# A fused model on one core: softmax division moved onto the exponentials, and score rings of three and four banks

## The chip, the cores and the metric

The kernel runs on one core of a Trainium2 chip. The metric is device time in microseconds (us). Five engines work beside each other, each through its own queue of instructions: TensorE (PE in the profile; its weight loads are PEld), VectorE (DVE), ScalarE (ACT), GpSimd (POOL) and SyncE. They meet at semaphores. TensorE writes to PSUM, which has eight banks of 512 fp32 columns a partition; VectorE and ScalarE read them.

## What is computed

```python
def reference(x, ...):                    # x: (4, 512, 128), fp32
    x = x + attn_a(layernorm(x), ...)     # 16 heads of 8
    x = x + ffn(layernorm(x), ...)        # mixing with the token before
    x = x + attn_b(layernorm(x), ...)     # 16 heads of 64, causal
    x = x + ffn(layernorm(x), ...)
    return x

def attn_b(inputs, Wqkv_w, Wqkv_b, Wo_w, Wo_b, ghost):
    Q, K, V = split(inputs @ Wqkv_w.T + Wqkv_b)
    scores = Q @ K.T / sqrt(64) + causal_mask
    m = max(scores, axis=-1)
    z = exp(scores - m)
    S = z / (sum(z, axis=-1) + ghost)     # ghost: one value a head
    return (S @ V) @ Wo_w.T + Wo_b
```

## The kernel before

All four batches' activations stay in SBUF. Matrix products of weights are made of three passes with high and low parts of both operands (`three_passes`, L326). The stages follow one another on TensorE: loading, the first attention (16.8 to 213.8 us of the profile), its end together with the first mixing layer (to 285.9), the second attention (to 645.3 up to the scores of the last pair), a tail, and the last batch's mixing. Each engine's program is written out by hand; what it does, and in what order, is the order of the calls.

**First attention** (`attention_a`). 16 steps `s` of four heads; batch `s // 4`, group `g = s % 4`. A step has eight segments; each makes two score tiles N of 128x512 (L640), which VectorE reduces to row maxima (L805), and two turned score tiles T (L647), of which ScalarE takes exponentials (L926). Two segments make a stretch, between and behind which stand other items: the output turn O of step s-3 (with the value projection V at g=1 and the output product W at g=3), the maxima M, the projections K and Q of step s+2, and the product of the exponentials with V (L670). PSUM banks are given out by two running numbers. `N_AT` counts score tiles, O, V and W, in a ring of banks 0 to 3 that VectorE frees; `T_AT` counts T, K, Q, M and a few others, in a ring of banks 4 to 6 that ScalarE frees. Bank 7 takes the product with V.

**Second attention** (`attention_b`). 32 pairs of heads, eight a batch: a step `p` of batch `b` for each. In step p TensorE makes the scores of pair p in four parts (`scores`, L1147, i = 0 to 3, of 128, 256, 384 and 512 columns, banks 0 to 3), and between them projects Q and K of pair p+1 (`project`, bank 7), turns the exponentials of pair p-1 so that keys lie on partitions (`turn(a, u)`, L1173, 20 transposes in six units, banks 4 and 5) and multiplies those of pair p-2 with the values (`times_values`, L1195, bank 6). VectorE takes maxima (L1345), ScalarE exponentials with their sums (L1496); `high` (L1485, ScalarE) and `low` (L1331, VectorE) split a projection; `copy_turned` (L1353 on VectorE, L1503 on ScalarE) takes turned units out of PSUM. In steps 0, 1, 3 and 4 the values are projected (L329 to L331), in step 2 the previous batch's output product is made (L1219); in step 7 (`ahead`) the next batch's layernorm is turned and its first Q and K made.

The division of the softmax is done on the product, and for that the reciprocals are brought to its layout. VectorE forms them in step p+1 (`reciprocals`, L1360 and L1364); GpSimd spreads them over 512 columns (`widen`, L1586, into `inv_wide`); TensorE turns these (`turn_reciprocals`, L1181, bank 7); ScalarE copies them to SBUF (`reciprocal_rows`, L1508, into `inv_chan`); VectorE multiplies the product in bank 6 with them (`finish`, L1371, into `out_at(p)`). Since bank 7 serves the projections too, `project` of Q waits for ScalarE's copy (`inv_sb`), and `turn_reciprocals` for the `low` of K.

In the tail the last pair's turns and products stand between the mixing (`Mixing`, L378, L382, L370) of batches 0 to 2 and the last output products.

## Time and profile before

| what | us |
|---|---|
| median of three runs | 702.71 (701.0 to 702.76) |
| the profiled execution | 702.63 |
| its span | 700.8 |
| first attention, steady part, 42.11 to 213.77 | 171.66 |
| second attention, batch 0, 285.86 to 369.85 | 83.99 |
| second attention, batch 1, 369.85 to 465.50 | 95.65 |
| second attention, batch 2, 465.50 to 561.16 | 95.66 |
| second attention, batch 3 up to its last step, 561.16 to 645.32 | 84.16 |
| last step of pairs and tail, 645.32 to 682.85 | 37.53 |
| last batch's mixing, 682.85 to 700.85 | 18.00 |

A batch is counted from the start of one of its first score products to that of the next batch's. In the rows further below a timeline row gives the start, the length, the engine, the line, the operation with its tiles, and a count; in square brackets stands the idle time just before it and what ended it. Matmuls are pipelined and their ends modelled, so the distance between two starts says more than a length. In a table by stage the columns are the length, then busy time and number of instructions for PE, PEld, DVE, ACT and POOL, the granted TensorE clock as a share of full speed, the DMA engines' busy share and GB/s.

### The profile page before, as it was taken

Reading aid. Unit: us, or ns where it says so; the run is one execution under the profiler, and the core shown is the slowest. Engines: PE = TensorE matmul, PEld = TensorE weight load, DVE = VectorE, ACT = ScalarE, POOL = GpSimd, SP = SyncE. Lnnn points to the kernel's source line nnn. Section 1 sums busy time; section 2 is a strip of 40 time slices with the busy share of each in tenths; the row PEclk is TensorE's granted clock in tenths of the full one; section 3 lists DMA queues with packets and bytes.
Section 4 is the critical chain, followed back from the end, with each engine's and each line's share of the span. In section 5 each row is a group of like instructions: output and inputs, shape, how many; then the busy total and the mean of one; then the engine's idle time right before and its main releaser. Section 6 shows DMA issues by size and latency. Waiting matters only on the chain. (4 is left out here: it accounts for less than half of the span.)

```text
span 700.8 us, 12261 instructions
## 1 busy us (share of the span) xinstructions
PE 648.9 (93%) x4160; PEld 380.3 (54%) x4160; DVE 519.0 (74%) x1397; ACT 425.1 (61%) x1037; POOL 170.7 (24%) x198
## 2 busy tenths in 40 slices
PE   3999999999999875799999999999999999999894
PEld 2544444444443434456656676656766566766573
DVE  4888878888888444587887857877577877588764
ACT  2178778878787642466666645766466666457431
POOL 5567684364420202010111000111001111001300
PEclk9589999999999987899999999999999999999996
DMA  8000000000000000000000000000000000000011
GB/s 260 19 1 2 1 1 2 1 0 1 1 1 1 1 0 1 0 1 1 1 1 1 2 1 1 1 1 1 1 2 1 1 1 1 1 1 1 0 31 31
DMA packets 8206, 6.70 MB, mean 10 GB/s; under 512 B 1233, under 2 KB 7633, under 8 KB 8017
## 3 DMA queue, kind: packets, MB, share of 16 engines
q1 hardware_dynamic: 7568, 5.85, 2.6%
q8 instruction: 34, 0.56, 0.3%
q14 instruction: 28, 0.22, 0.1%
q10 hardware_dynamic: 576, 0.07, 0.1%
HBM read 4.87 MB, written 1.05 MB: 8 GB/s over the span
## 5 line engine op out<-in xcount | busy, mean ns | idle before, releaser
L1496 ACT ACTIVATE probs<-ps,neg_max_b 128x128 f32<-128x128 f32 (+3 forms) x256 | 132.6, 525 | 99.6 <-DVE neg_max_b L1345 99.1
L805 DVE TENSOR_REDUCE neg_max<-ps 128x1 f32<-128x512 f32 x256 | 161.5, 684 | 31.4 <-PE ps L640 30.4
L926 ACT ACTIVATE probs<-ps 128x512 f32<-128x512 f32 x256 | 138.7, 602 | 43.6 <-PE ps L647 43.5
L1345 DVE CUSTOM_DVE_ANT_0 ps<-ps,causal_mask 128x128 f32<-128x128 f32 (+3 forms) x256 | 120.7, 513 | 27.8 <-PE ps L1147 27.7
L1586 POOL TENSOR_TENSOR inv_wide<-inv_b,zero 128x512 f32<-128x512 f32 x32 | 33.2, 1039 | 315.7 <-PE ps L1181 295.1
L1147 PE MATMUL ps<-stack 64*128 64x128 f32 (+3 forms) x768 | 94.7, 353 | 1.8 <-DVE stack L1331 1.8
L1173 PE MATMUL ps<-ident,probs 128*128 128x128 f32 x640 | 94.6, 279 | 1.2 <-ACT probs L1503 0.6
L1173 PEld LDWEIGHTS ps<-ident,probs 128*128 128x128 f32 x640 | 71.2, 141 | 40.1 <-ACT probs L1503 23.5
L647 PE MATMUL ps<-q_stack,stack 32*128 32x512 f32 x256 | 87.4, 507 | 3.5 <-ACT probs L926 2.3
L1195 PE MATMUL ps<-probs,v_b 128*64 128x256 f32 (+3 forms) x512 | 89.9, 451 | 0.0
L1147 PEld LDWEIGHTS ps<-stack 64*128 64x128 f32 x768 | 58.1, 187 | 46.5 <-issue 29.3
L640 PE MATMUL ps<-stack,q_stack 32*128 32x512 f32 x256 | 73.1, 529 | 2.4 <-DVE q_stack L849 1.5
L1353 DVE COPY probs<-ps 128x384 f32<-128x384 f32 x128 | 70.5, 551 | 3.3 <-PE ps L1173 2.5
L670 PE MATMUL ps<-probs,v_a 128*32 128x512 f32 x512 | 71.5, 632 | 0.2
L1331 DVE SCALAR_TENSOR_TENSOR stack<-ps,bqkb,stack 128x512 fp32r<-128x512 f32 x64 | 47.9, 749 | 28.9 <-ACT stack L1485 28.9
L640 PEld LDWEIGHTS ps<-stack,q_stack 32*128 32x128 f32 x256 | 29.3, 194 | 70.1 <-DVE neg_max L805 42.9
L1496 ACT ACTIVATION_READ_ACCUMULATOR probs<-ps,neg_max_b 128x1 f32 x256 | 51.5, 201 | 0.0
L1503 ACT ACTIVATE probs<-ps 128x512 f32<-128x512 f32 x64 | 38.3, 599 | 17.6 <-PE ps L1173 17.5
L1485 ACT ACTIVATE stack<-ps,bqkb 128x512 fp32r<-128x512 f32 x64 | 43.9, 686 | 6.8 <-PE ps L331 6.3
L647 PEld LDWEIGHTS ps<-q_stack,stack 32*128 32x128 f32 x256 | 34.1, 186 | 22.8 <-ACT probs L926 18.0
L1195 PEld LDWEIGHTS ps<-probs,v_b 128*64 128x64 f32 x512 | 28.3, 135 | 19.9 <-issue 11.2
L322 PE MATMUL ps<-ident,xn 128*128 128x128 f32 x64 | 14.5, 336 | 25.1 <-DVE xn L302 19.8
(136 smaller groups left out, 918.3 us busy)
## 6 DMA issues: line engine op xcount, KB each, us to landing
v_b<-in_wb SPq DMA_DIRECT2D x1, 1536.0 KB, 8.1
x_res<-in_x SPq DMA_DIRECT2D x4, 256.0 KB, 4.6
out<-x_res SPq DMA_DIRECT2D x4, 256.0 KB, 2.3
bvb<-in_bvb SPq DMA_DIRECT2D x1, 512.0 KB, 6.7
wob<-in_wob SPq DMA_DIRECT2D x1, 512.0 KB, 8.0
probs<-in_wka SPq DMA_DIRECT2D x1, 256.0 KB, 3.5
probs<-in_wqa SPq DMA_DIRECT2D x1, 256.0 KB, 3.7
ident<-in_ident ACTq DMA_DIRECT2D x1, 64.0 KB, 2.9
```

The lines of the kernel that those rows point to most:

```text
L640: pe.matmul(n_slot("N", s, i, a), q_stack(s)[r, qt * P:(qt + 1) * P], k_stack(s)[r, :], start=True, stop=True).then_inc(c.n_ps, 1)
L647: pe.matmul(t_slot("T", n, a), k_stack(g)[r, kt * P:(kt + 1) * P], q_turned(g)[r, :], start=True, stop=True).then_inc(c.t_ps, 1)
L670: mm = pe.matmul(ps[BLK * j:BLK * (j + 1), 7, :], c.v_a[:, b % 2, kt, GROUP * (g % GROUPS) + j, :], probs(j, kt), start=(kt == 0), stop=(k ...
L805: dve.tensor_reduce(c.neg_max[:, s % 2, j + a, qt:qt + 1], ps[:, n_bank(("N", s, i, a)), :], AX_X, ALU.max, negate=True).then_inc(c.n_free, 1)
L926: act.activation(probs(j + a, kt), ps[:, t_bank(("T", n, a)), :], ACT.Exp, scale=SCALE_A)\
L1147: mm = pe.matmul(ps[:, 2 * (i % 2) + a, 0:w], part(p, q_part)[rows, q], part(p, k_part)[rows, 0:w], start=(q_part, k_part) == (0, 2), stop ...
L1173: mm = pe.transpose(ps[:, unit_bank(a, u), col:col + P], p_at(p, a)[:, at:at + P], c.ident[:])
L1195: mm = pe.matmul(ps[HD_B * a:HD_B * (a + 1), 6, kt * P:S], c.v_b[:, kt, h * HD_B:(h + 1) * HD_B], pt_at(p, a)[:, COL_AT[kt]:COL_AT[kt] + w ...
L1331: dve.scalar_tensor_tensor(out=part(p, 2 * which + 1), in0=ps[:, bank, :], scalar=c.bqkb[:, which, p % PAIRS:p % PAIRS + 1], in1=part(p, 2 ...
L1345: dve.tensor_tensor_reduce(out=s, in0=s, in1=c.causal_mask[:, S - w:S], scale=-1.0, scalar=FLOAT_MAX, op0=ALU.add, op1=ALU.min, accum_out= ...
L1353: dve.tensor_copy(pt_at(p, a)[:, col:col + w], ps[:, unit_bank(a, u), 0:w]).then_inc(c.xp_dve, 1)
L1496: act.activation(p_at(p, a)[:, ROW_AT[i]:ROW_AT[i] + w], ps[:, 2 * (i % 2) + a, 0:w], ACT.Exp, scale=-1.0, bias=c.neg_max_b[:, h, i:i + 1] ...
```

## The change

The pairs of the second attention are counted by one running number n = 0 to 31 over all batches. The reciprocals are no longer spread and turned. GpSimd multiplies a pair's exponentials by them in place, in four instructions of two heads each (`normalise(n)`, 256, 512, 768 and 1024 elements a partition), and only then are they turned: `turn` waits for `p_normal`. So a pair is turned two steps after its scores (before: one) and multiplied with the values three steps after them (before: two), and three pairs of exponentials are kept (before: two). VectorE forms the reciprocals right behind the first maxima of the next step (before: behind the second). The product is now only copied out of bank 6, by ScalarE (`keep_output`), right behind the first exponentials. `finish`, `widen`, `turn_reciprocals`, `reciprocal_rows` and their tiles are gone, and Q's projection waits for nothing in bank 7 any more. Values are projected in steps 0, 1, 2 and 4, the output product is made in step 3; the last mixing's scratch and one output tile move to memory that is free by then. The tail is ordered anew. In the first attention the ring N gets banks 0 to 2 and the ring T banks 3 to 6.

```diff
 def n_bank(key):
-    return 2 + TAIL_N.index(key) % 2 if key in TAIL_N else N_AT[key] % 4
+    return 2 if key in TAIL_N else N_AT[key] % 3

 def t_bank(key):
-    return 4 + T_AT[key] % 3
+    return 3 + T_AT[key] % 4
...
-                elif N_AT[key] >= 4:
-                    pe.wait_ge(c.n_free, N_AT[key] - 3)
+                elif N_AT[key] >= 3:
+                    pe.wait_ge(c.n_free, N_AT[key] - 2)
...
-                if T_AT[key] >= 3:
-                    before = T_ORDER[T_AT[key] - 3]
+                if T_AT[key] >= 4:
+                    before = T_ORDER[T_AT[key] - 4]
...
-            def turn(b, p, a, u):
+            def turn(n, a, u):
                 if u == 0:
-                    pe.wait_ge(c.s_exp, nth(b, 2 * SCORES, 8 * p + 7 + a))
+                    pe.wait_ge(c.p_normal, TILES * (n + 1))
...
-            def turn_reciprocals(b, p):
-                pe.wait_ge(c.inv_sb, nth(b, PAIRS, p))
-                pe.wait_ge(c.wide_ok, nth(b, PAIRS, p + 1))
-                for qt in range(TILES):
-                    mm = pe.transpose(ps[:, 7, qt * P:(qt + 1) * P],
-                                      c.inv_wide[:, qt, :, :].rearrange("p a d -> p (a d)"), c.ident[:])
-                mm.then_inc(c.inv_turned, 1)
...
-                if following or ahead:
-                    pe.wait_ge(c.inv_sb, nth(b, PAIRS, p - 2))
-                    pe.wait_ge(c.kb_lo, nth(b, PAIRS, p + 1))
...
-            def reciprocals(b, p):
+            def reciprocals(n):
...
+                wait(dve, c.p_normal, TILES * n)
                 dve.reciprocal(c.inv_b[:], c.den_b[:]).then_inc(c.inv_ok, 1)
...
-                dve.tensor_tensor(out_at(p), ps[:, 6, :], c.inv_chan[:], ALU.mult).then_inc(c.ob_sb, 1)
...
-            def widen(b, p):
-
-                pool.wait_ge(c.inv_ok, nth(b, PAIRS, p + 1))
-                pool.wait_ge(c.inv_turned, nth(b, PAIRS, p))
-                pool.tensor_tensor(c.inv_wide[:], c.inv_b[:].rearrange("p a (t d) -> p t a d", d=1)
...
+            def normalise(n):
+
+                pool.wait_ge(c.inv_ok, n + 1)
+                for i in range(TILES):
+                    w = (i + 1) * P
+                    pool.tensor_tensor(p_rows(n, i), p_rows(n, i), c.inv_b[:, :, i:i + 1].broadcast_to([P, 2, w]),
+                                       ALU.mult).then_inc(c.p_normal, 1)
```

Three places show how instructions move. The first is TensorE's queue in a plain step (n = 13), from its third scores to the next step's first; `inv_wide` are the spread reciprocals, `probs` with `ident` are turns, `probs` with `v_b` products with the values. Before:

```order
L1147 MATMUL ps<-stack 128x384 x6
L1173 MATMUL ps<-ident,probs 128x128 x7
L1195 MATMUL ps<-probs,v_b 64x384 x2
L1147 MATMUL ps<-stack 128x512 x6
L1181 MATMUL ps<-ident,inv_wide 128x128 x4
L1173 MATMUL ps<-ident,probs 128x128 x3
L1195 MATMUL ps<-probs,v_b 64x256 x2
L1195 MATMUL ps<-probs,v_b 64x128 x2
L1147 MATMUL ps<-stack 128x128 x6
```

Now:

```order
L1148 MATMUL ps<-stack 128x384 x6
L1173 MATMUL ps<-ident,probs 128x128 x7
L1187 MATMUL ps<-probs,v_b 64x384 x2
L1148 MATMUL ps<-stack 128x512 x6
L1173 MATMUL ps<-ident,probs 128x128 x3
L1187 MATMUL ps<-probs,v_b 64x256 x2
L1187 MATMUL ps<-probs,v_b 64x128 x2
L1148 MATMUL ps<-stack 128x128 x6
```

Behind the last scores stand the last unit's three transposes, where the four of the reciprocals stood ahead of them; all else keeps its place, for pairs that are one step older.

The second is ScalarE's queue in the same step, from its first exponentials (`probs,sum_b`) to the next step's. Before (`inv_chan` is the copy of the turned reciprocals):

```order
L1496 ACTIVATE probs,sum_b<-ps,neg_max_b 128x128 x2
L1485 ACTIVATE stack<-ps,bqkb 128x512
L1503 ACTIVATE probs<-ps 128x512
L1496 ACTIVATE probs,sum_b<-ps,neg_max_b 128x256 x2
L1485 ACTIVATE stack<-ps,bqkb 128x512
L1503 ACTIVATE probs<-ps 128x512
L1496 ACTIVATE probs,sum_b<-ps,neg_max_b 128x384 x2
L1508 ACTIVATE inv_chan<-ps 128x512
L1496 ACTIVATE probs,sum_b<-ps,neg_max_b 128x512 x2
L1496 ACTIVATE probs,sum_b<-ps,neg_max_b 128x128 x2
```

Now (`probs` from `ps` right behind the first exponentials is the copy of the product):

```order
L1466 ACTIVATE probs,sum_b<-ps,neg_max_b 128x128 x2
L1479 ACTIVATE probs<-ps 128x512
L1455 ACTIVATE stack<-ps,bqkb 128x512
L1473 ACTIVATE probs<-ps 128x512
L1466 ACTIVATE probs,sum_b<-ps,neg_max_b 128x256 x2
L1455 ACTIVATE stack<-ps,bqkb 128x512
L1473 ACTIVATE probs<-ps 128x512
L1466 ACTIVATE probs,sum_b<-ps,neg_max_b 128x384 x2
L1466 ACTIVATE probs,sum_b<-ps,neg_max_b 128x512 x2
L1466 ACTIVATE probs,sum_b<-ps,neg_max_b 128x128 x2
```

A copy of 512 columns went from between the third and the fourth exponentials to right behind the first, ahead of `high` for Q and of the copy of a turned unit.

The third is TensorE's queue in the tail, from the end of the last pair's scores to the first mixing batch's turn of the layernorm (`xn`). Before:

```order
L1173 MATMUL ps<-ident,probs 128x128 x7
L1195 MATMUL ps<-probs,v_b 64x512 x2
L1173 MATMUL ps<-ident,probs 128x128 x10
L1195 MATMUL ps<-probs,v_b 64x384 x2
L1181 MATMUL ps<-ident,inv_wide 128x128 x4
L1173 MATMUL ps<-ident,probs 128x128 x3
L1195 MATMUL ps<-probs,v_b 64x256 x2
L1195 MATMUL ps<-probs,v_b 64x128 x2
L322 MATMUL ps<-ident,xn 128x128 x4
L1195 MATMUL ps<-probs,v_b 64x512 x2
```

Now:

```order
L1173 MATMUL ps<-ident,probs 128x128 x7
L1187 MATMUL ps<-probs,v_b 64x512 x2
L1187 MATMUL ps<-probs,v_b 64x384 x2
L1173 MATMUL ps<-ident,probs 128x128 x10
L1187 MATMUL ps<-probs,v_b 64x256 x2
L1187 MATMUL ps<-probs,v_b 64x128 x2
L1173 MATMUL ps<-ident,probs 128x128 x3
L308 MATMUL ps<-ident,xn 128x128 x4
L1173 MATMUL ps<-ident,probs 128x128 x7
L1187 MATMUL ps<-probs,v_b 64x512 x2
L1187 MATMUL ps<-probs,v_b 64x384 x2
```

Ahead of the layernorm's turn stand now only turns of the pair before the last and values of the one before that; the last pair's turns and two pairs' values stand behind it.

## Rows read from the trace of the kernel before

**Rows 1.** Busy time by stage (us, then busy and count of each engine, clock, DMA).

```profile
42.11:213.77 171.66, 169.83 (x1097) 73.49 (x1094) 143.30 (x258) 137.89 (x264) 88.79 (x100) 0.98 0.00 1
369.85:465.50 95.65, 94.34 (x653) 61.74 (x652) 72.17 (x229) 58.01 (x170) 10.77 (x11) 1.00 0.01 1
645.32:682.85 37.53, 34.51 (x248) 24.46 (x246) 26.69 (x89) 16.22 (x39) 6.74 (x9) 1.00 0.05 15
```

**Rows 2.** TensorE's timeline of one plain step (start, length, engine, line, operation, count).

```profile
434.19 0.55 PE L1147 MATMUL ps<-stack 64*128 64x128 f32 x6
...
442.38 0.66 PE L1181 MATMUL ps<-ident,inv_wide 128*128 128x128 f32 x4
442.88 0.49 PE L1173 MATMUL ps<-ident,probs 128*128 128x128 f32 x3
443.30 0.87 PE L1195 MATMUL ps<-probs,v_b 128*64 128x256 f32 x8
444.10 0.55 PE L1147 MATMUL ps<-stack 64*128 64x128 f32 x6
```

**Rows 3.** Waits of TensorE in the second attention (total us, times, longest).

```profile
PE ps L329 <- ACT inv_chan L1508: 2.9, 3, 1.0
```

**Rows 4.** Timeline of all engines early in the same plain step.

```profile
435.36 0.69 DVE L1371 TENSOR_TENSOR probs<-ps,inv_chan 128x512 f32<-128x512 f32 x1
...
436.64 0.60 ACT L1503 ACTIVATE probs<-ps 128x512 f32<-128x512 f32 x1
436.79 0.75 DVE L1331 SCALAR_TENSOR_TENSOR stack<-ps,bqkb,stack 128x512 fp32r<-128x512 f32 x1 [0.74 <-ACT stack L1485]
...
437.88 0.55 PE L1173 MATMUL ps<-ident,probs 128*128 128x128 f32 x3
...
438.18 0.48 PE L329 MATMUL ps<-xn_hi,wb_hi 128*128 128x512 f32 x1
```

**Rows 5.** Groups of GpSimd's instructions by form (busy us, mean ns).

```profile
L1586 POOL TENSOR_TENSOR inv_wide<-inv_b,zero 128x512 f32<-128x512 f32 x32 | 33.2, 1039 | 315.7 <-PE ps L1181 295.1 <-DVE inv_b L1364 20.6
L1039 POOL TENSOR_TENSOR stack<-pre,stack 128x512 fp32r<-128x512 f32 x16 | 20.5, 1282 | 1.3
```

**Rows 6.** GpSimd and VectorE in the timeline of the tail.

```profile
657.32 1.04 POOL L314 TENSOR_TENSOR rstd<-var_eps,minus_half 128x4 f32<-128x4 f32 x1
...
664.19 0.75 DVE L415 SCALAR_TENSOR_TENSOR probs<-probs,mu,xt 128x512 f32<-128x512 f32 x1
664.29 1.52 POOL L314 TENSOR_TENSOR rstd<-var_eps,minus_half 128x4 f32<-128x4 f32 x1
```

**Rows 7.** Busy time in two stretches of one step of the first attention.

```profile
121.88:124.66 2.78, 2.78 (x25) 1.14 (x22) 2.14 (x5) 2.20 (x5) 1.91 (x4) 1.00 0.00 0
...
131.03:134.20 3.17, 3.17 (x23) 1.20 (x19) 2.58 (x4) 3.11 (x7) 2.31 (x3) 1.00 0.00 0
```

**Rows 8.** Timeline of those stretches, and what `L647` (T tiles) waited for.

```profile
122.48 1.29 DVE L805 TENSOR_REDUCE neg_max<-ps 128x1 f32<-128x512 f32 x2 [0.64 <-PE ps L640]
123.23 0.50 PE L640 MATMUL ps<-stack,q_stack 32*128 32x512 f32 x1
...
129.22 0.47 PE L647 MATMUL ps<-q_stack,stack 32*128 32x512 f32 x1
129.61 0.50 PE L647 MATMUL ps<-q_stack,stack 32*128 32x512 f32 x1
...
  ACT probs L926: 10.8, 39
```

**Rows 9.** Busy time in the first two steps of the second attention.

```profile
285.86:295.30 9.44, 8.40 (x38) 5.50 (x38) 5.34 (x19) 5.09 (x17) 0.00 (x0) 0.64 0.00 0
295.30:305.59 10.29, 8.88 (x59) 5.91 (x58) 8.61 (x27) 7.23 (x23) 1.04 (x1) 1.00 0.01 2
```

**Rows 10.** TensorE's timeline in the tail.

```profile
655.00 1.08 PE L1195 MATMUL ps<-probs,v_b 128*64 128x512 f32 x4
...
661.66 1.01 PE L322 MATMUL ps<-ident,xn 128*128 128x128 f32 x4 [1.14 <-DVE xn L302]
```

More of the change, by code:

```diff
@@ L56, in nth @@
 def nth(b, per, n):
-    count = b * per + n
-    return max(count, 0) if isinstance(b, int) else count
-def each_batch(engine, batch):
-    batch(0, False, True, True)
-    for b in range(1, B - 1):
-        batch(b, True, True, True)
-    batch(B - 1, True, True, False)
-    batch(B, True, False, False)
+    return max(b * per + n, 0)
 class Chip:
@@ L1221, in output_product, with step @@
                 mm.then_inc(c.wob_ps, 1)
[L1223 to L1233 removed]
+            def step(n):
+                b, p = divmod(n, PAIRS)
+                following = p + 1 < PAIRS
+                ahead = p + 1 == PAIRS and b + 1 < B
+                scores(n, 0)
@@ L1318, in batch @@
-            def batch(b, prev, own, more):
-                if not own:
-                    finish(b)
-                    return
-                for p in range(PAIRS):
-                    step(b, p, prev, own, more)
-            each_batch(pe, batch)
+            for n in range(ALL):
+                step(n)
+            turn(ALL - 2, 0, 0)
+            turn(ALL - 2, 0, 1)
+            times_values(ALL - 3, 0)
+            times_values(ALL - 3, 1)
+            turn(ALL - 2, 0, 2)
+            turn(ALL - 2, 1, 0)
@@ L1391, in input_low, with step @@
                    .then_inc(c.xn_lo_ok, 1)
-            def step(b, p, prev, own, more):
-                turns = own if p >= 1 else prev
-                following = own and p + 1 < PAIRS
-                ahead = more and p + 1 == PAIRS
-                if own:
-                    maxima(b, p, 0)
-                if own if p >= 3 else prev:
-                    finish(b, p - 3)
+            def step(n):
+                b, p = divmod(n, PAIRS)
+                following = p + 1 < PAIRS
+                ahead = p + 1 == PAIRS and b + 1 < B
+                maxima(n, 0)
+                if n >= 1:
+                    reciprocals(n - 1)
@@ L1471, in batch @@
-            def batch(b, prev, own, more):
-                if not own:
-                    last_steps(b)
-                    return
-                for p in range(PAIRS):
-                    step(b, p, prev, own, more)
-            each_batch(dve, batch)
+            low(0, 0, c.qb_hi, c.qb_lo)
+            low(0, 1, c.kb_hi, c.kb_lo, bank=6)
+            for n in range(ALL):
+                step(n)
+            mix.statistics(dve, 0)
+            reciprocals(ALL - 1)
+            copy_turned(ALL - 2, 0, 1)
@@ L1514, in input_high, with step @@
                 act.activation(c.xn_hi[:], ps[:, 7, :], ACT.Copy).then_inc(c.xn_hi_ok, 1)
-            def step(b, p, prev, own, more):
-                turns = own if p >= 1 else prev
-                values = own if p >= 2 else prev
-                following = own and p + 1 < PAIRS
-                ahead = more and p + 1 == PAIRS
-                if own:
-                    exponentials(b, p, 0)
+            def step(n):
+                b, p = divmod(n, PAIRS)
+                following = p + 1 < PAIRS
+                ahead = p + 1 == PAIRS and b + 1 < B
+                exponentials(n, 0)
+                if n >= 4:
+                    keep_output(n - 4)
@@ L1533, in step @@
                 if ahead:
-                    high(b, p + 1, 0, c.qb_ps, c.qb_hi)
-                if turns:
-                    copy_turned(b, p - 1, 1)
-                if own:
-                    exponentials(b, p, 2)
-                if values and not ahead:
-                    reciprocal_rows(b, p - 2)
-                if ahead:
-                    high(b, p + 1, 1, c.kb_ps, c.kb_hi)
-                if own:
-                    exponentials(b, p, 3)
-                if ahead:
-                    reciprocal_rows(b, p - 2)
+                    high(n + 1, 0, c.qb_ps, c.qb_hi)
```

520 lines of the change are left out of this document (255 added, 265 removed).

## The prediction, made before the changed kernel ran

> **What bounds the kernel now.** I read the times first: the profiled execution took 702.63 us with a span of 700.8, so 1.83 lie around the span; the median of the three runs is 702.71, the same to 0.1, and I count from the execution's own time. Then the busy time by stage [rows 1]: TensorE is busy 169.83 of 171.66 us in the first attention and 94.34 of 95.65 in one batch of the second, with VectorE and ScalarE well below it. So an edit pays where it takes TensorE's instructions or waits away, and work moved to VectorE, ScalarE or GpSimd is free until one of them is late. Then TensorE's timeline of one plain step of the second attention [rows 2], 9.91 us from one `scores(i=0)` (434.19) to the next (444.10), with no gap in it; and the same for the first attention [rows 8].
>
> **Second attention: the turned reciprocals go.** They issue at 442.38 and what follows at 442.88, 0.50 for four transposes; the three that follow, `turn(1,2)`, take 0.42 to 443.30 [rows 2]. One transpose more is thus 0.08, and a part of the 0.50 is a change of operands that stays, since `turn(1,2)` now follows the scores itself. The ends are 4 × 0.08 = 0.32 and 0.50; I take 0.43, nearer to what the row shows whole, because the switch ahead of the reciprocals goes with them in part. 32 pairs are 13.8.
>
> **The wait in step p=0 goes.** Three times a batch's first step holds its Q projection until ScalarE has copied the turned reciprocals out of bank 7: 2.9 us in 3 [rows 3]. The new kernel has neither copy nor wait, so −2.9. Against it, in p=6 the 0.43 buys nothing three times, because the layernorm's transposes that follow in p=7 wait for VectorE's normalised rows, which hang on the statistics and not on TensorE: +1.3. A middle batch thus goes from 95.65 to about 95.65 − 8×0.43 − 0.97 + 0.43 ≈ 91.7, −4.0, and batch 3 up to its last step (seven pairs, no layernorm behind) loses 4.0 too.
>
> **What the steady step adds.** ScalarE's copy of the product (0.60 for 512 columns from PSUM, as the copy at 436.64 [rows 4]) moves from late in the step to right behind the first exponentials. It pushes `high` for Q and the copy behind it by 0.50. That copy ended at 437.24 and `turn(0,2)`, which waits for it, issued at 437.88 [rows 4]: 0.64 of cover, 0.14 left. VectorE's `low` for Q, ended at 437.54, is pushed alike, and the K projection that waits for it issued at 438.18 [rows 4]: again 0.64, 0.14 left. I take nothing; if hand-over eats the 0.14, each step loses 0.1 to 0.3, 3 to 8 us in all. VectorE loses `finish` (0.69 at 435.36 [rows 4]), so its later work comes no later.
>
> **GpSimd's division.** 2560 elements in four instructions take the place of one of 512. No row has this operation. The nearest are the widening with a broadcast operand, 1.04 for 512, and the product of two full operands, 1.28 for 512 [rows 5]: 5.2 and 6.4 us a pair. I take 5.2, since its second operand is a broadcast too, and keep both. It waits for the reciprocals, which take the place of `finish` (1.17 into the step) and are shorter, so it starts by 1.9 and ends by 7.1 to 8.3. Its reader, the first `turn`, stands in the next step behind the scores and the Q projection, so not before 9.5: at least 1.2 us of slack, and nothing on the path. From 8 to 9 us a pair the cover is gone, and each us beyond that is a us in a plain step.
>
> **A rule against it.** Where GpSimd ran beside VectorE's `L415`, which reads SBUF tiles alone, an operation of 1.04 took 1.52 [rows 6], so the two share something and the price there was 0.5. The Trainium skill, "SBUF — State Buffer", section "Who interferes with whom", says that a VectorE instruction with two SBUF inputs contends with a GpSimd one that reads SBUF, and that whichever comes second waits for the whole of the other. That the two block one another the trace agrees with; how long one may last no run here shows. By the row the tail loses 0.5, which is inside its bounds below. By the rule one of VectorE's mixing sums there could wait for a whole division of 1024 elements, an estimate of 2.1 us at the broadcast row's rate, and the sum would be 1.6 higher. In the steady step the row asks nothing, since VectorE's long operations there have an input in PSUM [rows 4].
>
> **Batch 0.** Turns start in step 2, no longer 1, and values in step 3. Steps 0 and 1 took 9.44 and 10.29 [rows 9]. Step 0 stays: TensorE was at a granted 0.64 and waiting. Step 1 loses twenty transposes (2.4 with their switches) and is then bound by the chain scores, maxima, exponentials: I take 8.4 (7.5 to 9.4). Step 2 becomes what step 1 was with its two value projections, 10.3 against 9.91, steps 3 to 7 lose 0.43 each, and step 3 no longer holds value projections (1.6) while step 2 does. The batch takes 84.0 before (285.86 to 369.85, [rows 1, 9]) and 78 to 79.5 after: −5.
>
> **The tail.** It takes 37.53 with TensorE busy 34.51 [rows 1]. It loses three turns of reciprocals (−1.5) and gains a pair's turns (twenty transposes and switches, 2.4) and a pair's values (1.0 for the first block row at 655.00 [rows 10], 0.8 + 0.8 for the rest: 2.6), +3.5. Now TensorE also waits for GpSimd's division of the last pair, about 2, where before it waited 1.14 for the layernorm [rows 10] at about the same place. I take +5.0 (3.5 to 9, the upper end if nothing hides the division's 5.2 to 6.4).
>
> Second attention and tail together: −5 − 4.0 − 4.0 − 4.0 + 5.0 = **−12.0**.
>
> **First attention: rings of 3 and 4.** A step there has four stretches of two segments; each issues four score tiles N and four turned tiles T, then products with V. The one with the output turn lasts 2.78 us, the one with the Q projection 3.17 [rows 7], the two between like the latter. In the three others the fourth T waits for a bank: the third issues at 129.22, the fourth at 129.61 [rows 8], 0.39 late, because with three T banks one holds K, Q or M. Weight loads of T waited for ScalarE 39 times in the 42 to 213 stretch, 10.8 us in all [rows 8], which is the three a step. A fourth bank frees it: 39 × 0.39 = 15.2, or 10.8 by the loads alone. Some comes back in the Q stretch, where ScalarE is busy 3.11 of 3.17 [rows 7]: when the others shrink to 2.8 it is late there by about 0.25 a step, 3.4.
>
> Three N banks cost in the stretch with the output turn. N takes five tiles there; the fourth score tile issued at 123.23, just after VectorE freed the first (it reduces the first two from 122.48 to 123.77 [rows 8]). With three banks it waits for the second, at 123.8: +0.6. The other stretches have 1.3 us of projection between their halves, and by then the bank is free. In two of four steps the value projection or the output product shares the stretch and covers part; I take 0.4 a step, 5.4 over the 13.9 steps (171.66 / 12.3). Net −15.2 + 3.4 + 5.4 = −6.4, or about −0.5 a step of 12.3. The start-up, at a half clock and with fewer score tiles queued for VectorE, may give 1 back and the clock's dips may shift: ends −12 and +3. I take **−6.4**.
>
> **Sum.** 702.6 − 12.0 − 6.4 = **684.2**. Its own range is 677 to 690.
>
> **Rivals.**
> *Only the second attention gains.* The rings cancel: the fourth T bank frees TensorE, but VectorE (2.58 of 3.17 [rows 7]) hands back three N banks that much later, or ScalarE is the next bound. 702.6 − 12.0 = 690.6. The same time comes if the rings give their 6.4 and the 0.14 of cover in the steady step does not hold (28 × 0.25 = 7). For it: the covers are thin in both. Against: N tiles outside the output stretch have a projection between them.
> *The rings give all of it.* No N wait, no collision on ScalarE: −15 in place of −6.4, 675. Against it is the reduction that ends at 123.77.
> *Three score banks stall TensorE in every stretch.* Slower. If a reduced bank is handed back so late that the fourth N waits 0.6 in each of the four stretches, a step gains 1.2 from T and pays 2.4: +1.2 × 13.9 = +17, so 707 with the second attention's gain. It is decided where the stretch without wait (2.8) is shorter than VectorE's four reductions and their hand-over (2.58 + 0.5). That is close, but then the stretch goes back to 3.1 and no further, which speaks for about zero.
> *GpSimd late.* In place and over three dimensions it may run at half the rate of the rows, 10 to 12 us. It starts 1.9 into one step and is read some 1.3 into the next, so a step is then at least 0.6 longer than the division. At 10.5 us a batch loses 3.5 plain steps × 1.2 and keeps 0.4 on four others, +2.6, over 3.7 batches +9.6; with −2.9, +5.0 and −6.4 that is 708. It decides from some 10.2 us a pair. No row of the division's kind points there.
>
> **Chances.** Forecast 0.50; only the second attention 0.22 (687 to 695); all of the rings 0.10 (670 to 677); score banks stalling 0.09; GpSimd late 0.09. The range 673 to 695 holds the first, the second and part of the third, 0.8. A measurement of this kernel can tell 0.3%, 2.1 us, from no change. Faster by more: 0.50 + 0.22 + 0.10, less what the thin covers may take with both failing, 0.80. Within: 0.06, from the two slow cases at their mild end. Slower: 0.14.
>
> **What would show it.** In the second attention: a plain step of 9.48, no gap ahead of `turn(0,2)` or the K projection, no wait of the Q projection in p=0, and GpSimd's four operations over by 8 us into the step; a wait of `turn(0,0)` for GpSimd would be the last rival. In the first attention: three stretches of 2.8 to 3.0, the output stretch at 3.2 to 3.4, a step of 11.8. In the tail: 42 to 43 us, with a wait for the division. It would be wrong if TensorE gets new gaps of a few tenths in each step, or if the half-speed stretches of the clock grow.

## The result and the profile after

The changed kernel takes 692.6 us (median of four, 691.74 to 694.45) against 702.74, a ratio of 0.9869 with a 95% interval of 0.9849 to 0.989: faster by 10.1 us between the medians where 18.5 were forecast, or by 9.2 after the ratio (the medians alone would give 0.9856). The interval leaves out 1, so the kernel is faster, though by less than 2%. The time lies in the range (673 to 695), the sign is right, and the gain is about half of the forecast. The profiled execution is the slowest of the four, 694.45 with a span of 692.7, so its stages give 8.1 of the 10.1.

The stages, cut at the same instructions in both kernels:

| stage | before | forecast | after | change |
|---|---|---|---|---|
| first attention, steps 0 and 1 | 25.30 | within the next row | 30.43 | +5.1 |
| first attention, step 2 on | 171.66 | −6.4 | 165.05 | −6.6 |
| its end and the first mixing | 72.09 | 0 | 71.02 | −1.1 |
| batch 0 | 83.99 | −5.0 | 80.28 | −3.7 |
| batches 1 and 2 | 95.65, 95.66 | −8.0 | 92.10, 92.07 | −7.1 |
| batch 3 up to its last step | 84.16 | −4.0 | 80.38 | −3.8 |
| last step, tail and last mixing | 55.53 | +5.0 | 64.55 | +9.0 |

The last two stages stand in one row, because 682.85 before and 674.70 after are only 18.0 us ahead of the span's end and not the same instruction. Counted to the end of the last output product, the tail went from 37.46 to 47.50 and the last mixing from 18.07 to 17.01, with a shorter half-clock stretch in it.

The busy time by stage of the kernel after, answering [rows 1] (stretch, length, then busy and count of PE, PEld, DVE, ACT, POOL, granted clock, DMA):

```profile
16.82:47.25 30.43, 26.64 (x75) 13.12 (x75) 21.64 (x42) 7.24 (x12) 19.78 (x22) 0.53 0.05 14
47.25:212.30 165.05, 157.64 (x1098) 68.07 (x1094) 144.72 (x258) 137.89 (x264) 86.38 (x98) 0.99 0.00 1
...
363.60:455.70 92.10, 90.94 (x622) 58.01 (x621) 67.03 (x221) 57.46 (x169) 41.69 (x35) 1.00 0.01 1
...
628.15:674.70 46.55, 40.86 (x265) 27.49 (x264) 28.18 (x90) 18.16 (x43) 14.65 (x14) 0.93 0.04 11
```

In the first row TensorE is busy 26.64 of 30.43 us; in the third GpSimd's busy time has gone from 10.77 to 41.69 and TensorE is still the bound. The last row, which ends 18.0 us ahead of the span's end, is 9 us longer than its counterpart, and its clock is 0.93.

TensorE's timeline of the same plain step as [rows 2] shows the part of the forecast that held:

```profile
425.02 0.55 PE L1148 MATMUL ps<-stack 64*128 64x128 f32 x6
...
432.33 0.96 PE L1148 MATMUL ps<-stack 64*128 64x512 f32 x6
433.23 0.55 PE L1173 MATMUL ps<-ident,probs 128*128 128x128 f32 x3
433.70 0.87 PE L1187 MATMUL ps<-probs,v_b 128*64 128x256 f32 x8
434.51 0.33 PE L1148 MATMUL ps<-stack 64*128 64x128 f32 x2
```

From 425.02 to 434.51 it is 9.49, against 9.91: 0.42 less for the four transposes. GpSimd's timeline in the same steps, with a layernorm's part behind the second division:

```profile
426.67 4.90 POOL L1547 TENSOR_TENSOR probs<-probs,inv_b 128x256 f32<-128x256 f32 x4 [6.29 <-DVE inv_b L1352]
436.10 4.91 POOL L1547 TENSOR_TENSOR probs<-probs,inv_b 128x256 f32<-128x256 f32 x4 [4.52 <-DVE inv_b L1352]
441.26 0.20 POOL L297 TENSOR_TENSOR var_eps<-mean_var,eps 128x4 f32<-128x4 f32 x1 [0.25 <-DVE mean_var L279]
```

A pair's division takes 4.90, starts 1.6 into the step and is over 6.6 into it.

### The profile page after: what moved, and what is told of

The parts are those of the page before. It is cut to its first block and busy times, and to the rows that moved or that the text cites. A ratio compares the mean times of both kernels' runs of the same rounds, so it can differ in the third digit from the quotient of the medians.

```text
span 692.7 us, 11898 instructions
## 1 busy us (share of the span) xinstructions
PE 627.6 (91%) x4032; PEld 361.5 (52%) x4032; DVE 502.0 (72%) x1365; ACT 423.2 (61%) x1037; POOL 294.7 (43%) x294
## 5 line engine op out<-in xcount | busy, mean ns | idle before, releaser
L1547 POOL TENSOR_TENSOR probs<-probs,inv_b 128x256 f32<-128x256 f32 (+3 forms) x128 | 156.9, 1258 | 196.5 <-DVE inv_b L1352 196.5
L912 ACT ACTIVATE probs<-ps 128x512 f32<-128x512 f32 x256 | 140.9, 613 | 36.6 <-PE ps L633 36.3
L1173 PE MATMUL ps<-ident,probs 128*128 128x128 f32 x640 | 96.6, 281 | 1.2 <-ACT probs L1473 0.9
L626 PE MATMUL ps<-stack,q_stack 32*128 32x512 f32 x256 | 77.0, 529 | 9.0 <-DVE neg_max L791 7.2
L633 PE MATMUL ps<-q_stack,stack 32*128 32x512 f32 x256 | 74.7, 503 | 1.3 <-DVE xn_lo L827 1.3
L656 PE MATMUL ps<-probs,v_a 128*32 128x512 f32 x512 | 69.9, 618 | 3.1 <-ACT probs L912 2.0
L626 PEld LDWEIGHTS ps<-stack,q_stack 32*128 32x128 f32 x256 | 29.3, 194 | 81.7 <-DVE neg_max L791 62.7
L1021 POOL TENSOR_TENSOR stack<-pre,low_mask 128x512 fp32r<-128x512 f32 x16 | 16.7, 1042 | 60.9 <-ACT pre L889 55.1
L1473 ACT ACTIVATE probs<-ps 128x512 f32<-128x512 f32 x64 | 38.7, 604 | 6.3 <-PE ps L1173 5.7
L297 POOL TENSOR_TENSOR var_eps<-mean_var,eps 128x4 f32<-128x4 f32 x16 | 4.4, 274 | 89.5 <-DVE mean_var L279 89.5
```

The costliest lines, as they stand in the source:

```text
L626: pe.matmul(n_slot("N", s, i, a), q_stack(s)[r, qt * P:(qt + 1) * P], k_stack(s)[r, :], start=True, stop=True).then_inc(c.n_ps, 1)
L633: pe.matmul(t_slot("T", n, a), k_stack(g)[r, kt * P:(kt + 1) * P], q_turned(g)[r, :], start=True, stop=True).then_inc(c.t_ps, 1)
L656: mm = pe.matmul(ps[BLK * j:BLK * (j + 1), 7, :], c.v_a[:, b % 2, kt, GROUP * (g % GROUPS) + j, :], probs(j, kt), start=(kt == 0), stop=(k ...
L912: act.activation(probs(j + a, kt), ps[:, t_bank(("T", n, a)), :], ACT.Exp, scale=SCALE_A)\
L1173: mm = pe.transpose(ps[:, unit_bank(a, u), col:col + P], p_at(n, a)[:, at:at + P], c.ident[:])
L1547: pool.tensor_tensor(p_rows(n, i), p_rows(n, i), c.inv_b[:, :, i:i + 1].broadcast_to([P, 2, w]), ALU.mult).then_inc(c.p_normal, 1)
```

## The experiments

Theory, from the table: the steady terms of the forecast were right; what is missing was lost where the engines are not in their steady state. Three score banks are too few in the first two steps, which have no turned tiles to put between the scores (+5), and the tail waits for GpSimd and for layernorm rows (+4 more than forecast). Rivals: the rings bring nothing in any stage and the division brings all; GpSimd's reads hold VectorE up in every step; the clock alone makes both losses.

**The division without the rings** (`e1_division_only`).

```diff
-    return 2 if key in TAIL_N else N_AT[key] % 3
+    return 2 + TAIL_N.index(key) % 2 if key in TAIL_N else N_AT[key] % 4
...
-    return 3 + T_AT[key] % 4
+    return 4 + T_AT[key] % 3
...
```

> The change without its rings: the first attention keeps four score banks and three for turned tiles, as before. Theory (the two halves add up, and the rings' own part is a loss of some 5 us in the first two steps, a gain of about 2 after them and two half-clock dips less): the third step of the first attention starts at 42.1 again and not at 47.25, the second attention starts at 285.9, its batches take 80.3, 92.1, 92.1 and 80.4, the tail some 46.5, so 702.7 - 14.6 + 9.1 = 697. Rival (the division carries all of the gain and the rings nothing): 692.6, as the whole change. Rival (the tail's half-clock stretches belong to the rings): 694.

Measured: 694.0 us, ratio 0.9888 (0.987 to 0.9907). Steps 0 and 1 of the first attention take 25.34, batch 0 takes 79.13, batches 1 and 2 take 92.07 and 92.10, and what follows the last scores' start 62.75 in place of 64.55. The start went back to 42.15 as expected. The total came 3 us below the 697 because the tail's 9.1 came from one execution, the longest of four; here it is 7.2, and batch 0 is 1.1 shorter too. The rival that gives the tail's half-clock stretches to the rings names the same 694, but it does not hold: this run, without the new rings, has one such stretch in its tail (656.1 to 659.6), and so have the runs of the third experiment (649.5 to 652.9) and of the pair steps' layernorm (637.2 to 640.6) below, which have both rings. The second one is seen in the profiled execution of the change alone.

**The rings without the division** (`e2_rings_only`), the kernel before with the three-bank and four-bank rings and their waits.

> The kernel before with the rings of three and four alone. Theory: first two steps 30.4 us in place of 25.3 (+5), plain steps 12.0 in place of 12.33, steps with the value projection 13.7 in place of 13.3, the half-clock dips at 99.8 and 154.4 gone (-4.5); the second attention starts 2.5 earlier and all else is as before: 700.2. Rival (the dips do not hang on the rings, and come back elsewhere): 704 to 705, slower than before.

Measured: 700.63 us, ratio 0.9982 (0.997 to 0.9995), as the theory had it to 0.4. Steps 0 and 1 take 30.64, step 2 on 164.55. The rival on the half-clock dips falls. Busy time in the two stretches where the kernel before had them, of the run without the new rings and then of the run with them:

```profile
99.80:103.20 3.40, 3.40 (x14) 1.14 (x10) 1.75 (x4) 1.67 (x4) 1.60 (x1) 0.50 0.00 0
154.40:157.80 3.40, 3.40 (x16) 1.53 (x9) 1.78 (x3) 1.63 (x4) 0.00 (x0) 0.50 0.00 0
```

```profile
99.80:103.20 3.40, 2.95 (x23) 1.33 (x21) 3.03 (x6) 2.04 (x4) 3.24 (x5) 1.00 0.00 0
154.40:157.80 3.40, 3.40 (x28) 1.82 (x26) 2.48 (x5) 2.70 (x6) 0.00 (x0) 1.00 0.00 0
```

The clock is 0.50 with the old rings and 1.00 with the new, and no half clock comes between 47.6 and 252 in the run with them. (The two runs are not at the same point of their work there, so the other columns can't be compared.) Why the clock fell there with the old rings is not shown. The two parts of the change add up: 8.7 without the rings and 2.0 with them alone make 10.7, the whole change is 10.1.

**Four score banks for the first two steps** (`e3_four_at_start`). Bank 3 belongs to the scores up to step 1 and to the turned tiles from step 2; each item waits for the last user of its bank.

```diff
+N_SWITCH = N_AT[("N", 2, 0, 0)]
+T_SWITCH = T_AT[("T", 2 * SEGS - T_FIRST, 0)]
...
+    n_banks = [n % 4 for n in range(N_SWITCH)]
+    ring = [k for k in n_banks[-4:] if k != 3]
+    n_banks += [ring[n % 3] for n in range(len(N_ORDER) - N_SWITCH)]
+    t_banks = [4 + n % 3 for n in range(T_SWITCH)]
+    ring = [3] + t_banks[-3:]
+    t_banks += [ring[n % 4] for n in range(len(T_ORDER) - T_SWITCH)]
...
```

> The change, with the fourth score bank kept in the first two steps of the first attention and handed to the turned tiles from the third step on. Theory (the five us at the start are score tiles that wait for VectorE to free one of three banks, and the half clock that lasts longer by it): third step at 42.1, not 47.25; the rest as with the change: 692.6 - 5 = 687.6. Rival (the start is long because the clock stays at half speed, whatever the banks): third step still near 47, 692.6. Half of it would show two causes.

Measured: 688.11 us, ratio 0.98 (0.9785 to 0.9814); 4.5 below the change, and the third step starts at 42.25. First TensorE's timeline of the change in step 0, then the same place with four banks:

```profile
24.05 0.80 PE L626 MATMUL ps<-stack,q_stack 32*128 32x512 f32 x3
25.63 0.79 PE L626 MATMUL ps<-stack,q_stack 32*128 32x512 f32 x1 [0.78 <-DVE neg_max L791]
26.35 0.80 PE L315 MATMUL ps<-xn_hi,wqa_hi 128*128 128x512 f32 x1
```

```profile
23.45 0.89 PE L652 MATMUL ps<-stack,q_stack 32*128 32x512 f32 x4
24.27 0.80 PE L315 MATMUL ps<-xn_hi,wqa_hi 128*128 128x512 f32 x1
```

With three banks three score tiles issue at once and the fourth waits for a reduction; four tiles last 24.05 to 26.35, 2.30, and the projection behind them starts that much later. With four banks they take 23.45 to 24.27, 0.82. In the two steps TensorE waits five times for a reduction, 3.7 us in all, where the kernel before waits once, 0.8.

The wait is only a part of the loss. Three tiles together lasted 0.80 and the fourth alone 0.79, where four together lasted 0.89: tiles of four heads, on 32 rows each, overlap on TensorE, and one that comes late runs by itself. The whole stage, of the kernel before and then of the run with four banks (whose second row is the rest of the first attention), shows this and the clock:

```profile
16.81:42.11 25.30, 24.40 (x76) 13.11 (x76) 21.45 (x42) 7.31 (x12) 17.40 (x20) 0.53 0.07 23
16.82:42.25 25.43, 24.53 (x75) 13.11 (x76) 21.45 (x42) 7.29 (x12) 17.56 (x20) 0.53 0.07 22
42.25:206.71 164.46, 157.14 (x1098) 67.80 (x1094) 144.66 (x258) 137.84 (x264) 88.65 (x100) 1.00 0.00 1
```

Against the kernel before, the change has TensorE idle for 3.79 in place of 0.90 and busy for 26.64 in place of 24.40, with the same work: of its 5.1, 2.9 are waits and 2.2 more busy time, as the lost overlap would have it. The change and both of these runs spend this stage at a granted clock of 0.53, so the longer half-speed stretch of the change (it rose to 1.00 at 49.2, here at 42.0) goes with the longer stage. The rival that the clock alone did it falls, since the same half clock with a fourth bank gives 25.4.

**The tail's first layernorm two steps earlier** (`e4_early_norm`): statistics and rows at the places in step n = 30 where the other layernorms have them, GpSimd's part ahead of the last division.

```diff
+                if n == ALL - 2:
+                    mix.statistics(dve, 0)
...
+                if n == ALL - 2:
+                    ln_normalise(c, dve, mix.l, 0)
...
+                if n == ALL - 2:
+                    mix.pool(pool, 0)
...
```

> The change, with statistics, GpSimd's part and normalised rows of the tail's first mixing batch made two steps earlier, beside the pair steps. Theory (in the tail VectorE's normalised rows, 2.20 us in place of 1.11, stand behind the last pair's division on the shared port, and GpSimd's part stands ahead of that division): no wait of 2.09 ahead of the first turn of the layernorm, division of the last pair about 1 us earlier, tail 2 us shorter: 690.6. Rival (TensorE then waits for the division itself, so nothing is won): 692.6. If the half-clock stretches in the tail come from those waits, up to 3.4 more: 687.

Measured: 692.48 us, ratio 0.9847 (0.9828 to 0.9866), no gain. The wait of 2.09 was gone, but another took its place. The timeline of VectorE, ScalarE and TensorE in step 31, and the clock in the two stretches from that step's start on:

```profile
629.76 1.11 DVE L288 TENSOR_SCALAR xn<-x_res,mean_var,rstd 128x128 f32<-128x128 f32 x4
...
630.38 0.62 PE L1148 MATMUL ps<-stack 64*128 64x256 f32 x6
...
631.96 0.59 ACT L1482 ACTIVATE probs<-ps 128x512 f32<-128x512 f32 x1
...
632.65 1.97 PE L1187 MATMUL ps<-probs,v_b 128*64 128x512 f32 x4 [1.65 <-issue]
```

```profile
628.83:632.20 3.37, 2.17 (x21) 1.55 (x19) 3.33 (x15) 2.38 (x9) 0.47 (x1) 1.00 0.00 0
632.20:639.00 6.80, 6.35 (x22) 3.30 (x24) 2.92 (x10) 2.95 (x10) 4.43 (x4) 0.50 0.01 4
```

VectorE made the rows (1.11) at the end of step 30, ahead of step 31's first maxima; these hold the exponentials, and behind the first exponentials stands `keep_output` (631.96, over at 632.55), for which `times_values` waits. A wait of 1.65 ahead of 632.65 followed, and 6.8 us of half clock. So the rows could be made earlier, but not at this place, which neither theory nor rival had; the last experiment finds a better one.

**The last pair's division cut to 8 columns** (`e5_last_div_small`).

```diff
-                    w = (i + 1) * P
-                    pool.tensor_tensor(p_rows(n, i), p_rows(n, i), c.inv_b[:, :, i:i + 1].broadcast_to([P, 2, w]),
+                    w = 8 if n == ALL - 1 else (i + 1) * P
+                    pool.tensor_tensor(p_rows(n, i)[:, :, 0:w], p_rows(n, i)[:, :, 0:w], c.inv_b[:, :, i:i + 1].broadcast_to([P, 2, w]),
```

> The change, with the last pair's division cut to 8 columns of each row (the rest of that pair's exponentials stays undivided). Theory (in the tail VectorE's normalised rows and TensorE's last turns stand behind this one division, 4.9 us on GpSimd): the rows take 1.11 again in place of 2.20, the wait of 2.09 ahead of the layernorm's turn shrinks to under 1, the tail is 1.5 to 2.5 shorter: 690.5. Rival (the tail's excess is transposes, products and half-clock stretches alone): 692.6.

Measured: 690.65 us, ratio 0.9831 (0.9809 to 0.9852): 2.0 below the change, as expected. The layernorm's rows and TensorE's turn of them, first in the change and then here (TensorE, VectorE and GpSimd in one timeline):

```profile
640.00 4.90 POOL L1547 TENSOR_TENSOR probs<-probs,inv_b 128x256 f32<-128x256 f32 x4
...
643.56 2.20 DVE L288 TENSOR_SCALAR xn<-x_res,mean_var,rstd 128x128 f32<-128x128 f32 x4
645.13 0.49 PE L308 MATMUL ps<-ident,xn 128*128 128x128 f32 x2 [2.09 <-DVE xn L288]
```

```profile
643.11 1.11 DVE L288 TENSOR_SCALAR xn<-x_res,mean_var,rstd 128x128 f32<-128x128 f32 x4
...
643.59 1.01 PE L308 MATMUL ps<-ident,xn 128*128 128x128 f32 x4 [0.99 <-DVE xn L288]
```

Beside the division, which is over at 644.90, the four row operations take 2.20, without it 1.11. Their lengths in the change (shortest, median, longest, in ns) show that only one of them was held:

```profile
L288 DVE TENSOR_SCALAR xn<-x_res,mean_var,rstd x4: 333/336/1429, 643.6 to 645.4; 128x128 f32<-128x128 f32 x4
```

It is the first, from 643.56 to 644.99: it lasted until the division's last instruction (1.90 for 1024 elements) was over. The wait ahead of the turn is 1.1 shorter without that, but not gone; the rest of the 2.0 goes with the clock, since this run's profile has no half clock in the tail.

**Every division cut to 8 columns** (`e6_all_div_small`), with `w = 8` for all pairs.

> The change, with every pair's division cut to 8 columns of each row (the rest stays undivided). Theory (in the pair steps the division is wholly covered and takes nothing from VectorE): plain steps 9.48, value steps 11.08, p=7 11.7, as with the division; only the tail gains, as in the run with the last pair's alone: 690.5. Rival (GpSimd's reads of SBUF hold VectorE up a little in every step): steps of 9.3 and less, 686.

Measured: 690.69 us, ratio 0.9836 (0.9816 to 0.9856), the same as with the last one alone. Busy time of batch 1:

```profile
363.60:455.70 92.10, 90.95 (x624) 58.04 (x622) 67.05 (x220) 57.45 (x169) 8.44 (x35) 1.00 0.01 1
```

GpSimd is busy 8.44 in place of 41.69, and the batch takes 92.10 as before, VectorE 67.05 as with the division (67.03). In the pair steps the division costs nothing.

**Each division twice** (`e7_div_twice`), for the first 29 pairs once into spare memory.

```diff
+                    if n < ALL - 3:
+                        pool.tensor_tensor(spare[:, 2 * ROW_AT[i]:2 * ROW_AT[i + 1]]...,
+                                           p_rows(n, i), c.inv_b[:, :, i:i + 1].broadcast_to([P, 2, w]), ALU.mult)
```

> The change, with each division made twice for the first 29 pairs (once into spare memory), so GpSimd's part of a pair takes 9.8 in place of 4.9. Theory (cover ends at some 9 us a pair): plain steps p=5 and p=6 wait for GpSimd and last 10.2 to 10.5, all longer steps are as they were, some +1.5 a batch: 698. Rival (the cover is much larger): 692.6. Rival (the cover is thinner, or the port is held): every step grows, 710 and more.

Measured: 710.01 us, ratio 1.011 (1.009 to 1.0129), 12 more than expected. The last plain step of a batch took 10.24, as the theory of the cover has it, and the plain step ahead of it 9.49, unchanged. But p=7 took 14.9 to 15.9 in place of 11.7. Of the 17.4 us over the change, the three steps p=7 are some 11, the four plain steps ahead of p=7 some 3, and two early steps of batch 0 some 3.5. The waits of TensorE in the second attention (total, times, longest):

```profile
PE ps L308 <- DVE xn L288: 9.0, 3, 3.0
PE ps L1173 <- POOL probs L1551: 5.5, 6, 2.8
```

The largest is not for a division. GpSimd's part of the layernorm stands behind the division in its queue, and so do VectorE's rows and TensorE's turn of them: 3.0 in each of three batches, and a stretch of half clock comes with each (358.96, 457.94, 553.52). That the cover ends at some 9 us was right for the turns and left out what else GpSimd has to do.

**Rows early everywhere, with four banks at the start** (`e8_start4_norm`): statistics in p=5, rows in p=6 between the first maxima and the reciprocals, for the tail's first batch likewise; the second batch's rows between two copies of the last pair.

```diff
...
                 maxima(n, 0)
+                if p + 2 == PAIRS and b + 1 < B:
+                    ln_normalise(c, dve, 2, b + 1)
+                if n == ALL - 2:
+                    ln_normalise(c, dve, mix.l, 0)
                 if n >= 1:
                     reciprocals(n - 1)
...
```

> The change with four score banks in the first two steps, and with the layernorms of the pair steps and of the tail made earlier: statistics in p=5, normalised rows in p=6 ahead of the reciprocals, for the tail's first batch likewise, for its second between two copies of the last pair. Theory (p=7 of 11.7 against 11.1 and the tail's waits of 2.1 and 1.0 are VectorE's rows coming late): 688.1 - 3 x 0.6 - 3.1 = 683. Rival (something else is late there next): 686 to 688.

Measured: 678.69 us, ratio 0.9667 (0.9645 to 0.9688), 14 below the change and 4 below the theory. Batches 1 and 2 take 90.98 and 90.99, and the last step and tail, again up to 18.0 us ahead of the span's end:

```profile
619.67:658.18 38.51, 35.67 (x258) 24.95 (x257) 24.81 (x77) 17.30 (x42) 13.44 (x12) 1.00 0.03 8
```

That is 38.5 against 46.6, at a clock of 1.00 throughout. This version beats both kernels. Two runs split its gain of 9.4 over the run with four banks alone: they find 3.3 and 4.0. The other 2.1 goes with the second batch's rows, which only this run moves; they were not tried alone.

**The pair steps' layernorm alone** (`e9_start4_p7`).

> The change with four score banks in the first two steps, and with the layernorm of the pair steps alone made earlier (statistics in p=5, rows in p=6); the tail as in the change. Theory (p=7 loses 1.4 three times to VectorE's rows coming behind the last maxima of p=6): p=7 takes 10.3 in place of 11.7, p=6 0.25 more, the tail stays at some 62.7 with what follows it: 688.1 - 3 x 1.1 = 684.8. Rival (the run that moved both gained it all in the tail, by a clock that did not fall): p=7 as here, but 688.

Measured: 684.86 us, ratio 0.9754 (0.9738 to 0.977), 3.3 below the run with four banks alone and within 0.1 of the theory. The turn of the layernorm in p=7, in the change and here:

```profile
443.99 0.55 PE L1148 MATMUL ps<-stack 64*128 64x128 f32 x6
445.32 1.10 PE L308 MATMUL ps<-ident,xn 128*128 128x128 f32 x4 [0.78 <-DVE xn L288]
```

```profile
438.76 0.55 PE L1174 MATMUL ps<-stack 64*128 64x128 f32 x6
439.25 0.66 PE L308 MATMUL ps<-ident,xn 128*128 128x128 f32 x4
```

It issued 1.33 behind the scores' start in the change and 0.49 here; p=7 takes 10.3 in place of 11.7, p=6 0.25 more.

**The tail's first layernorm alone, in its new place** (`e10_start4_tail`).

> The change with four score banks in the first two steps, and with the statistics and rows of the tail's first batch alone made two steps earlier; the second batch's and the pair steps' as in the change. Theory (in the tail the rows wait for the last pair's division, 2.20 in place of 1.11 behind a wait of 2.09): no wait ahead of the first turn of the layernorm, tail with what follows 62.7 - 2.6 = 60.1, so 685.5. Rival (TensorE then waits as long for the division itself): 688. If the half-clock stretch in the tail goes too: 683.8.

Measured: 684.09 us, ratio 0.9741 (0.9722 to 0.9761), 4.0 below the run with four banks alone. The first turn of the layernorm has no wait (here, and then the 1.00 that the second batch's still has):

```profile
638.14 0.60 PE L308 MATMUL ps<-ident,xn 128*128 128x128 f32 x4
...
647.01 1.01 PE L308 MATMUL ps<-ident,xn 128*128 128x128 f32 x4 [1.00 <-DVE xn L288]
```

The stretch of half clock that the tail of the run with four banks alone had (at 649.5) is not in this profile. The tail with what follows is 58.99 against 62.72, 2.1 of the difference the wait and the rest with the clock.

## Why the prediction was right or wrong

Two steps failed: the start of the first attention, put at about nothing (+5.1 measured), and the tail (+5.0 forecast, +7.2 to +9.0 measured). The terms follow in the prediction's order, the start last.

**The turned reciprocals.** Right: a step lost 0.42 to 0.44, against 0.43. **The wait in p=0.** Gone as forecast; the step went from 12.5 to 11.34, 1.2 of the 1.4 forecast. **p=6 and p=7.** Mis-sized: I gave p=6's 0.43 up to the wait for VectorE's rows and counted no more. Plain p=6 did get shorter, to 9.48, and p=7 got longer, 11.7 in place of 11.5. TensorE reached the turn sooner and the rows came no sooner, and TensorE waits 0.78 for them. Moving the rows is worth 1.1 a batch (the run with the pair steps' layernorm alone), which the forecast did not see as open. Batches 1 and 2 thus lost 3.55 and 3.6 and not 4.0.

**The steady step's thin cover.** Right: `turn(0,2)` issued at 428.73, 3.71 into the step (before: 3.69 [rows 4]), and the K projection at 429.03, 4.01 into it (before: 3.99). ScalarE's copy ended at 428.56 and VectorE's `low` at 428.86, each 0.17 ahead of its reader, where 0.14 was forecast. The rival in which this cover does not hold fails.

**GpSimd's division.** Right, and a little under the lower bound: 4.90 a pair against 5.2, over 6.6 into the step where 7.1 to 8.3 was forecast, and by the run without divisions it costs the pair steps nothing. The rival of a late GpSimd is ruled out at 4.9; its break-even of 10.2 us was too high, because the doubled one (9.8) was already slower than the kernel before. What I left out there: I named the turn as the only reader, and not the layernorm's part in GpSimd's queue, nor the half-clock stretches that came with the waits of 3 us.

**The rule on the shared interface.** The price by the row (0.5) was too low and the rule's place was another: not VectorE's mixing sums but the layernorm's rows were held, for 1.09 (2.20 against 1.11 above), and the first of them until the division's last instruction was over. I had asked for two SBUF inputs; these have one and two scalars. The Trainium skill, "SBUF — State Buffer", section "Who interferes with whom", also says that VectorE's `tensor_scalar` can, when its operands allow, run in a mode that takes the pair of ports shared with GpSimd, and that whichever of the two comes first then locks the other out for its whole length. The trace agrees: the first row operation was held to the end of the division's last instruction (644.99 against 644.90), and not held without it. In which mode it ran the trace does not show.

**Batch 0.** Forecast −5; 80.28 in this profile, 79.13 and 79.14 in the runs of the first and third experiment, so −4.9. The rest is a stretch of half clock in this execution (298.3 to 301.8), and the stage ahead of it is about as much shorter: the two together went from 156.08 to 151.30. Within the batch two errors cancel: in those two runs step 1 took 7.4 where 8.4 was forecast, and step 2 took 11.1 where 10.3 was.

**The tail.** Wrong by 4.0 in the profiled execution and by some 2.2 in the others (62.7 for the tail and the last mixing, against 55.5). TensorE's added work was sized about rightly: 3.5 against 3.0, by the run with all rows early, whose tail stays at a clock of 1.00 and has TensorE busy for 37.48 up to the end of the last output product (before: 34.51). The waits were not: I had TensorE wait about 2 for the division itself, and the layernorm's 1.14 gone. It waited for the division nowhere, but 3.8 in three for the layernorm's rows, of which the division, by holding VectorE, makes 1.1. Waits of TensorE in the tail of the change (total, times, longest):

```profile
PE ps L308 <- DVE xn L288: 3.8, 3, 2.1
```

Left out too were the stretches of half clock that came behind them, two in the profile of the change:

```profile
646.60:650.00 3.40, 3.40 (x11) 1.18 (x11) 2.84 (x9) 0.67 (x2) 2.07 (x2) 0.51 0.00 0
656.80:660.20 3.40, 3.40 (x14) 2.36 (x15) 2.82 (x12) 0.60 (x1) 1.58 (x2) 0.51 0.00 0
```

At half speed a busy 3.4 us does the work of 1.7, so the two are some 3.4 of the 9.0. The runs of the first and third experiment have one and are 1.8 shorter.

**The rings, from step 2 on.** The term was −6.4 and measured −6.6 (−7.1 and −7.2 in the two ring runs), but that the number came out is luck, for it is not made up as forecast. The stretches of a plain step in the change, answering [rows 7]:

```profile
123.80:127.17 3.37, 3.01 (x25) 1.14 (x21) 2.78 (x7) 2.64 (x5) 2.22 (x4) 1.00 0.00 0
127.17:129.92 2.75, 2.75 (x25) 1.25 (x21) 2.43 (x5) 2.13 (x5) 0.00 (x0) 1.00 0.00 0
129.92:132.68 2.76, 2.76 (x24) 1.03 (x20) 2.51 (x5) 2.56 (x6) 0.40 (x1) 1.00 0.00 0
132.68:135.79 3.11, 3.02 (x24) 1.23 (x20) 2.93 (x5) 3.11 (x8) 2.42 (x3) 1.00 0.00 0
```

The output stretch pays 0.6 (2.78 to 3.37), the next two gain 0.43 each, and the Q stretch, where ScalarE is busy all of its 3.11, gains 0.06: 0.33 a plain step (12.0 against 12.33), where 0.5 on the mean was forecast. Steps with the value projection lose 0.4 (13.31 to 13.71), where I had that projection cover a part. What brings the sum back is that the two half-clock dips at 99.8 and 154.4 go (the second experiment), which I had only as a range: the two steps that held them (15.7 each before, 13.4 after) make 4.5 of the 6.6, all other steps 2.1. The rival of four stalled stretches is ruled out by these rows.

**The start of the first attention.** This is the largest step that failed: "the start-up, at a half clock and with fewer score tiles queued for VectorE, may give 1 back". It gave 5.1 back, 1.6 in step 0 and 3.5 in step 1, and the forecast's sum had nothing for it. I priced the three score banks in a stretch of the steady step, where turned tiles stand between the scores and cover the reduction, and carried that price to two steps that have no turned tiles until late in step 1. There the fourth of four tiles waits for a reduction (3.7 us in five waits) and then runs alone, and TensorE and VectorE take turns. That four banks cure it is shown; that turned tiles would have covered it is read from the steady steps, not tried. Four banks for these two steps give 4.5 back. With this term at +5 and the tail at +7.2, the same sum comes to 691.4, against a measured 692.6.

## What to carry to other kernels

Size a ring of buffers by each stage that uses it, the first steps too: a ring that is covered by interleaved work in the steady state can stall where that work has not begun, and a ring may change its size on the way, as in the third experiment between steps 1 and 2. When work goes to an engine with slack, list everything in that engine's queue, and everything on other engines that it can hold up: in the change the matmuls never waited for the division, but VectorE's rows beside it did, and in the doubled run the layernorm's small operations behind it. When a step gets shorter, what used to be just in time (rows for p=7, 0.2 late before and 0.78 after) comes late; move it one step ahead and the gain is had again.

## What the runs showed of the hardware

- A `tensor_scalar` of VectorE from SBUF took 2.20 for four beside GpSimd's division and 1.11 without it; all of the difference is in the first, which ended with the division's last instruction (1.43 against 0.34). VectorE's work in the pair steps, most of it on PSUM, took the same time beside the division (67.03 busy a batch with it, 67.05 without).
- GpSimd's product with a broadcast operand took 4.90 for 2560 elements in four instructions, the last 1.90 for 1024.
- Matmuls on 32 rows each overlapped: at a clock of 0.50, one tile of 512 columns alone lasted 0.79, three together 0.80, four together 0.89 (steps 0 and 1 of the first attention).
- The granted clock fell to half (0.50) in or just behind waits of TensorE of 1 to 3 us in otherwise full stretches: 1.65 ahead of 632.65 in the fourth experiment with 6.8 us at 0.50 from 632.20 on, and 2.09 and 1.00 in the tail of the change with 3.4 us each. Not every such wait brought it: the 2.09 of the first and third experiment and the 1.00 of the last one had none behind them. What decides it was not tried.
